# Causal attention and an FP4 feed-forward: two-step blocks, column tiles and a new order of quantized slices

### What does this kernel compute?

```python
xn = layernorm(x)                                  # x: (8, 2048, 1024), per batch row
q, k, v = xn @ Wq + bq, xn @ Wk + bk, xn @ Wv + bv # 16 query heads, 4 key/value heads of 64
a = softmax(causal(q k^T / 8)) v
s = (layernorm(a) * ln_g + ln_b) @ Wo + bo

def fp4_quant_dequant(x):                          # blocks of 16 along the last axis
    scale = maximum(max(abs(xb)) / 6.0, 1e-12)
    return GRID[searchsorted(MID, abs(xb / scale))] * sign(xb) * scale

def fp4_linear(x, w):                              # inputs and weights are quantized
    return fp4_quant_dequant(x) @ fp4_quant_dequant(w).T

h = silu(fp4_linear(xn, w_gate)) * fp4_linear(xn, w_up)   # 1024 -> 2816
out = x + s * silu(fp4_linear(h, w_down))                 # 2816 -> 1024
```

### What does the change do?

The attention loop takes two steps at a time: the logits of two later steps and the scores, then `values` for both, then `sums` for both. `values` puts the two heads' 64 columns of V into two column tiles of one bank; `sums` multiplies ones by 256-column pieces of the probabilities in four 32-column tiles. The copies out of PSUM are two instead of four, and `normalize` rearranges the reciprocals with eight small copies. In chunks 0 and 1 the mask for the row maxima is added by extra matmuls in `score` in place of VectorE's addition. The order of the feed-forward becomes G2, G3, D2, G0, D3, G1, D0, D1. Only 32 weight slices (before: all 44 of gate and up) and the x slices of chunks 2 and 3 are quantized ahead of it; the rest is placed in the feed-forward, in the first two G stages by a running count of time (`left`). The normalized input of chunks 0 and 1 is stored as it is, and loaded and quantized during D2 and D3. The diff, cut to its core:

```diff
-PROJ_UNITS = (6, 8, 7, 5)
-ATTN_UNITS = (0, 4, 6, 8)
-
-
-FFN = (("G", 0), ("G", 1), ("D", 0), ("G", 2), ("D", 1), ("G", 3), ("D", 2), ("D", 3))
+PROJ_UNITS = (4, 6, 5, 6)
+ATTN_UNITS = (0, 0, 3, 8)
+NU = sum(PROJ_UNITS) + sum(ATTN_UNITS)
+FFN = (("G", 2), ("G", 3), ("D", 2), ("G", 0), ("D", 3), ("G", 1), ("D", 0), ("D", 1))
...
-    A_p = ps[:, 2048:3072].rearrange("p (h t) -> p h t", t=512)
+    A_p = ps[:, 2048:2560]
+    D_p = ps[:, 2560:2816]
+    O_p = ps[:, 2048:3072].rearrange("p (h t) -> p h t", t=512)
...
 
 
     QU = []
     for c in range(NC):
         w0 = sum(1 for u in QU if u[0] == "w")
         QU += [("w", w0 + i) for i in range(PROJ_UNITS[c])]
-        QU += [("x", c, tq) for tq in range(4)]
+        if c >= 2:
+            QU += [("x", c, tq) for tq in range(4)]
         QU += [("w", w0 + PROJ_UNITS[c] + i) for i in range(ATTN_UNITS[c])]
...
         for i in range(NHC if kind == "G" else 8):
             here = []
+            if (si, i) == (0, 8):
+                for o in range(8):
+                    B_UNITS["O", NC - 1, o] = [(len(QU), ("w", ku))] if o % 2 else []
+                    QU += [("w", ku)] * (o % 2)
+                    ku += o % 2
             if kind == "G":
-                for _ in range(spread(len(D_UNITS), 2 * NHC, gi) if gi < 2 * NHC else 0):
-                    here.append(("w", kw))
-                    kw += 1
-                if 8 <= i < 16:
-                    n = spread(4, 8, i - 8)
+                if si == 1 and i < 8:
+                    here.append(("h", FFN[0][1]) + hu[8 + i][2:])
+                elif 8 <= i < 16:
+                    here += hu[spread(4, 8, i - 8) and (i - 8) // 2:][:spread(4, 8, i - 8)]
                 elif i >= 16:
-                    n = spread(4, 6, i - 16) + (8 if i == NHC - 1 else 0)
-                else:
-                    n = 0
-                here += [("h", c) + hu[c].pop(0) for _ in range(n)]
-                gi += 1
+                    n = sum(spread(4, 6, k) for k in range(i - 16))
+                    here += hu[4 + n:4 + n + spread(4, 6, i - 16)]
+                if si < 2:
+                    left += 12.3 - sum(2.9 + 0.72 * NGROUPS[u[2]][1] for u in here)
+                    first = ku
+                    while ku < len(WUNITS):
+                        nt = 8 if ku < len(GU_UNITS) else D_UNITS[ku - len(GU_UNITS)][2]
+                        if left < 2.9 + 0.72 * nt and (si, i) < (1, NHC - 1):
+                            break
+                        left -= 2.9 + 0.72 * nt
+                        ku += 1
+                    here = [("w", k) for k in range(first, ku)] + here
+            elif si in (2, 4):
+                here += [("x", si // 2 - 1, i)] if i < 4 else hu[8 + 2 * (i - 4):10 + 2 * (i - 4)]
+            elif si == 6 and i < 4:
+                here += hu[8 + 2 * i:10 + 2 * i]
             B_UNITS[kind, c, i] = [(len(QU) + j, u) for j, u in enumerate(here)]
             QU += here
+    X_ORDER = [u[1] for u in QU if u[0] == "x" and u[2] == 0]
...
     def attn_ticks(c, i):
-        return spread(4 * (4 + ATTN_UNITS[c]), NP * n_steps(c), i)
+        return spread(4 * (ATTN_UNITS[c] + (4 if c >= 2 else 0)), NP * n_steps(c) // 2, i // 2) if i % 2 else 0
...
+            if c + 2 < NC:
+                sp.wait_ge(nm_v, 4 * (LN_X[c] + 1))
+                sp.dma_start(out=xq_d[c, :, :, :], in_=XB[c % 2]).then_inc(xq_out[c % 2], 16)
...
-                                kb_t[r, p % 2, kc * 512:kc * 512 + w], start=True, stop=True,
+                                kb_t[r, p % 2, kc * 512:kc * 512 + w], start=True, stop=(kc < c or c >= 2),
                                 tile_position=(64 * h, 0))
+            if kc == c and c < 2:
+                for j in range(2):
+                    for h in range(2):
+                        r = slice(64 * h, 64 * h + 64)
+                        ins = pe.matmul(X_p[:, h, qt * 128:qt * 128 + 128], pm_t[r, 0, j, :], pm_t[r, 1, j, :],
+                                        start=False, stop=(j == 1), tile_position=(64 * h, 0))
             ins.then_inc(x_pe, 1)
...
-        def attend(c, p, s):
+        def values(c, p, s):
...
             for h in range(2):
-                ins = pe.matmul(A_p[:, h, off:512], v_t[:, kt, p % 2, 64 * h:64 * h + 128],
-                                probs[g % 3][:, h, off:512], start=(s == 0), stop=(s == n_steps(c) - 1))
+                pe.matmul(A_p[64 * h:64 * h + 64, off:512], v_t[:, kt, p % 2, 128 * h:128 * h + 64],
+                          probs[g % 3][:, h, off:512], start=(s == 0), stop=(s == n_steps(c) - 1),
+                          tile_position=(0, 64 * h))
+        def sums(c, p, s):
+            g = first_step(c, p) + s
+            off = k_tile(c, s)[1]
+            n = n_steps(c)
+            for f in range(2):
+                lo = max(off, 256 * f)
+                if lo >= 256 * f + 256:
+                    continue
+                last = n - 1 if c > 0 else 1 + 2 * f
+                for h in range(2):
+                    j = 64 * h + 32 * f
+                    ins = pe.matmul(D_p[j:j + 32, lo - 256 * f:256], ones[:, 0:32],
+                                    probs[g % 3][:, h, lo:256 * f + 256], start=(s == 0), stop=(s == last),
+                                    tile_position=(0, j))
             ins.then_inc(av_pe, 1)
...
-                    elif p + 1 < NP:
-                        logits(c, p + 1, s + 2 - n)
-                    if p + 2 < NP:
-                        score(c, p + 2, s)
-                    if s == 1 and p + 1 < NP:
+                for s0 in range(0, n, 2):
+                    for s in (s0, s0 + 1):
+                        if p + 2 < NP and s == s0:
+                            score(c, p + 2, s)
+                        if s + 2 < n:
+                            logits(c, p, s + 2)
+                        elif p + 1 < NP:
+                            logits(c, p + 1, s + 2 - n)
+                        if p + 2 < NP and s > s0:
+                            score(c, p + 2, s)
+                    if s0 == 0 and p + 1 < NP:
                         max_rows(c, p + 1)
-                    attend(c, p, s)
+                    values(c, p, s0)
+                    values(c, p, s0 + 1)
+                    sums(c, p, s0)
+                    sums(c, p, s0 + 1)
...
-            ac.activation(den[0:64, :], A_p[64:128, 0, :], AF.Copy)
-            ac.activation(den[64:128, :], A_p[0:64, 1, :], AF.Copy)
-            ac.activation(num[0:64, :], A_p[0:64, 0, :], AF.Copy)
-            ac.activation(num[64:128, :], A_p[64:128, 1, :], AF.Copy).then_inc(avc_a, 1)
+            ac.activation(den[:, 0:256], D_p, AF.Copy)
+            ac.activation(num, A_p, AF.Copy).then_inc(avc_a, 1)
...
-            if kc == c:
+            if kc == c and c >= 2:
                 d = X_p[:, :, qt * 128:qt * 128 + 128]
                 ve.tensor_tensor(d, d, tri_t.unsqueeze(1).broadcast_to([128, 2, 128]), ALU.add)
...
-            spread_reciprocal(den, den)
+            ve.transpose(tr_t[:, 0:256], den[:, 0:256])
+            ve.drain()
+            ve.reciprocal(rc[:, 0:8], tr_t[:, 0:256].rearrange("p (b k) -> p b k", k=32)[:, :, 0])
+            ve.drain()
+            for h in range(2):
+                for q in range(2):
+                    for f in range(2):
+                        ve.tensor_copy(rc2[64 * h + 32 * q:64 * h + 32 * q + 32, 8 * f:8 * f + 8],
+                                       rc[64 * h + 32 * f:64 * h + 32 * f + 32, 0:8])
+            ve.drain()
+            ve.transpose(den.rearrange("p (b k) -> p b k", k=32), rc2.unsqueeze(2).broadcast_to([128, 16, 32]))
+            ve.drain()
             ve.tensor_tensor(attn[:, p, :], num, den, ALU.mult).then_inc(at_v, 1)
...
                         row_max(c, p + 2, s)
-                    if s == 1:
-                        if p + 1 < NP:
-                            max_cols(c, p + 1)
-                        if p > 0:
-                            normalize(c, p - 1)
+                    if s == 1 and p + 1 < NP:
+                        max_cols(c, p + 1)
+                    if s == 2 and p > 0:
+                        normalize(c, p - 1)
```

More of the change, by code:

```diff
@@ L104, in build_nc @@
     blk_d = nc.inline_tensor(blk.reshape(128, 512), name="blk_c").ap()
+    half = np.arange(128)[:, None] % 64
+    em = [np.arange(128)[None, :] == half + 64 * j for j in range(2)]
+    bm_ = [np.arange(128)[None, :] > half + 64 * j for j in range(2)]
+    hi = np.concatenate([np.where(e, 0x3F80, 0) for e in em] + [np.where(b, 0xF149, 0) for b in bm_], axis=1)
+    hi = hi.astype(np.uint16)
+    pm_d = nc.inline_tensor(np.ascontiguousarray(hi).view(np.float32), name="pm_c").ap()
     cx = contextlib.ExitStack()
@@ L154, in build_nc @@
     rc = mem[:, 51296:51312]
+    rc2 = mem[:, 52760:52776]
     bq_t = mem[:, 51312:51320]
@@ L160, in build_nc @@
     eps = mem[:, 51346:51347]
+    pm_t = mem[:, 52500:52756].bitcast(BF16).rearrange("p (w j m) -> p w j m", w=2, j=2)
```

(143 more changed lines are left out.)

12 lines of the change are left out of this document (2 added, 10 removed).

### What did one profiled run look like?

The page is one execution under the profiler, slowest core; times in us unless marked ns, Lnnn a source line. Parts: engine busy times, 40 slices in busy tenths (PEclk is TensorE's granted clock), DMA queues, the critical chain, the costliest instruction groups (busy, mean ns, idle before and its releaser), DMA issues.

```text
span 3807.8 us, 30990 instructions; the slowest of 8 cores (3795.4 to 3807.8 us)
## 1 busy us (share of the span) xinstructions
PE 3425.9 (90%) x9536; PEld 1470.4 (39%) x9536; DVE 1846.5 (48%) x2946; ACT 806.5 (21%) x1035; POOL 122.2 (3%) x237
## 2 busy tenths in 40 slices
PE   5679988998999989996999959979999889999899
PEld 2234333433334333332444424434444334443344
DVE  4768766876655656652326754671013610135100
ACT  1234233413343133332211211110000100011000
POOL 0010000000000000000000000000000000000000
PEclk9779989999999999998999979989999999999999
DMA  4203301230002200102323313323222232222342
GB/s 127 78 12 126 118 12 67 83 127 12 23 34 83 97 31 1 45 34 97 107 91 120 114 51 126 115 78 119 101 78 78 79 113 107 78 77 79 109 120 90
DMA packets 85185, 307.70 MB, mean 81 GB/s; under 512 B 10144, under 2 KB 10528, under 8 KB 79776
## 3 DMA queue, kind: packets, MB, share of 16 engines
q1 hardware_dynamic: 63392, 236.50, 18.4%
q10 hardware_dynamic: 14976, 46.14, 3.8%
q0 software_dynamic: 6656, 23.07, 1.8%
HBM read 245.91 MB, written 59.77 MB: 80 GB/s over the span
## 4 chain that ended last, share of the span: by engine, by line
PE 76%; DVE 11%; DVEq 5%; issue 4%; ACT 3%; DMA 1%; SPq 0%; ACTq 0%
PE ps L656 28%; PE ps L670 13%; PE ps L562 13%; PE ps L544 7%; PE ps L592 5%; PE ps L605 3%; DVE mem L1005 2%; DVEq L876 2%; PE ps L523 2%; DVE mem L909 2%; PE ps L645 1%; PE ps L548 1%; DVE mem L911 1%; DVE mem L900 1%; PE ps L581 1%
## 5 line engine op out<-in xcount | busy, mean ns | idle before, releaser
L656 PE MATMUL ps<-mem 128*128 128x512 f32 x2816 | 1215.5, 594 | 75.2 <-DVE mem L1110 44.3
L656 PEld LDWEIGHTS ps<-mem 128*128 128x128 f32 x2816 | 537.0, 191 | 753.0 <-issue 753.0
L670 PE MATMUL ps<-mem 128*128 128x512 f32 x1408 | 614.3, 599 | 76.2 <-ACT mem L840 51.9
L562 PE MATMUL ps<-mem 128*128 128x512 f32 (+3 forms) x1280 | 575.1, 575 | 46.7 <-ACT mem L732 46.7
L1005 DVE TENSOR_REDUCE mem<-ps 128x2 f32<-128x1024 f32 (+2 forms) x320 | 339.7, 1062 | 234.1 <-PE ps L523 221.3
L670 PEld LDWEIGHTS ps<-mem 128*128 128x128 f32 x1408 | 270.6, 193 | 419.6 <-issue 419.6
L1110 DVE TENSOR_TENSOR mem<-mem,ps 128x512 f32<-128x512 f32 x88 | 60.4, 688 | 727.2 <-PE ps L656 699.1
L826 ACT ACTIVATE mem<-ps 128x1024 f32<-128x1024 f32 (+1 forms) x320 | 283.4, 896 | 512.7 <-PE ps L548 512.0
L754 ACT ACTIVATE mem<-mem 128x1024 bf16<-128x1024 f32 (+2 forms) x156 | 139.3, 893 | 991.6 <-DVE mem L900 985.9
L544 PE MATMUL ps<-mem 64*128 64x512 f32 (+3 forms) x1280 | 336.2, 603 | 9.0 <-ACT mem L826 4.7
L562 PEld LDWEIGHTS ps<-mem 128*128 128x128 f32 x1280 | 222.7, 198 | 293.7 <-issue 284.4
(11 more groups left out here) (75 smaller groups left out, 1847.4 us busy)
## 6 DMA issues: line engine op xcount, KB each, us to landing
mem<-wgq SPq DMA_DIRECT2D x88, 512.0 KB, 3.7
mem<-wuq SPq DMA_DIRECT2D x88, 512.0 KB, 4.6
mem<-wdq SPq DMA_DIRECT2D x32, 1408.0 KB, 6.6
mem<-wq ACTq DMA_DIRECT2D x32, 512.0 KB, 3.5
mem<-wo ACTq DMA_DIRECT2D x32, 512.0 KB, 3.7
mem<-wg SPq DMA_DIRECT2D x22, 512.0 KB, 3.3
mem<-wu SPq DMA_DIRECT2D x22, 512.0 KB, 3.3
wgq<-mem SPq DMA_DIRECT2D x22, 512.0 KB, 2.7
```

Of the source, the lines that this page charges most:

```text
L562: ins = pe.matmul(A_p[:, h, off:512], v_t[:, kt, p % 2, 64 * h:64 * h + 128], probs[g % 3][:, h, off:512], start=(s == 0), stop=(s == n_st ...
L656: ins = pe.matmul(S_p[gi % 2][:, w, :], GW[gi % 2][:, w, i, :], XB[c % 2][:, i, :], start=(i == 0), stop=(i == 7))
L670: ins = pe.matmul(o_bank(di), DW[di % 2][:, i, :], hq[c % 2][:, i, :], start=(i == 0), stop=(i == NHC - 1))
```

### How long did it take before?

| | before |
|---|---|
| median of 3 runs | 3816.51 us (3809.35 to 3884.53) |
| profiled execution, its own time | 3809.41 us |
| its span (slowest core; all cores 3795.4 to 3807.8) | 3807.8 us |
| TensorE busy in the span | 3425.9 us (90%), 9536 matmul records |
| VectorE, ScalarE, GpSimd busy | 1846.5, 806.5, 122.2 us |
| TensorE busy in 1400 to 1600 us (attention, last chunk) | 183.3 of 200 us |
| mean granted TensorE clock, as a share of full speed | 0.960 |

### What was expected?

The prediction took TensorE to bound attention in the later chunks and the feed-forward, busy 3426 of 3808 us. Its terms, 120 + 96 + 85 - 15 + 25 + 30 = 341 us saved, gave 3476 us, between 3390 and 3570.

### What happened to the run time?

The kernel now needs 6.8% less time.

The changed kernel takes 3597.49 us, median of 4 runs (3557.53 to 3848.73); the ratio to the kernel before is 0.9317, with a 95% interval of 0.9169 to 0.9465. The profiled execution took 3557.53 us, with a span of 3556.0 us on the slowest core against 3807.8 us before: 252 us less.

What follows compares the result with a forecast made beforehand.

Steps and rivals of the forecast that it cites:

- 120 for the products: Attention's value and denominator products: about 110 us saved by column tiles, perhaps 10 us more by pairing the steps.
- Column tiles run side by side: Attention steps: values about 1.0 us, denominators about 0.5 us, saving 0.4 us in each of about 272 full-step equivalents.
- the rival of tiles that run one after another: Attention products: denominators cost another 1.9 us a step, about 515 us, giving about 4110 us; chance of slower 0.06.
- 85 us less waiting in attention: TensorE's waits for row maxima (69.6 and 43.3 us) and the accumulator's copies (46.7 us): about 85 us go.
- 96 us of bursts: Ends of gate stages: spreading the eight-slice bursts removes delays of 44.3 us (next gate group) and 51.9 us (down projections).
- 25 us of DMA waits: Waiting for weights (30.9 us) and like DMA waits: 25 us may go.
- First projections and clock: First projections: fewer stalls there, and in the clock that falls after them, save 30 us.
- The mask on TensorE: First two chunks: the masking matmuls cost perhaps 15 us.

### Why was the prediction right in direction and too large?

It forecast 341 us less and a time of 3476 us, between 3390 and 3570 us. The median came to 3597.49 us, above that range; the profiled execution, at 3557.53 us, lies just inside its upper end, with a span 252 us shorter than before. Faster, by the mechanisms named, was right. The 89 us that are missing from the sum divide in two: attention lost 132 us where the terms for it (120 for the products, 85 for waits, less 15 for the mask) add up to 190 us, and the feed-forward lost 90 us where 121 us (96 and 25) were forecast. The last term, 30 us at the start, came out. Point by point:

- **Column tiles run side by side: right.** The values of two steps took 1.87 us where products of 128 columns took 3.63 us, which rules out the rival of tiles that run one after another. A steady step of the last chunk fell from 3.41 us to 2.78 us: 0.38 us by the tiles (3.16 us with two-step blocks and no tiles), close to the 0.4 us forecast, and 0.25 us by pairing, far more than the 10 us over the kernel that the prediction gave it. That values and denominators were busy 107 us less (575 to 468 us), against 110 us forecast for the tiles, is partly luck: with blocks and no tiles they were busy for 538 us.
- **85 us less waiting in attention: wrong, the step that failed most.** The term was mis-sized: the waits that it named, for row maxima and for copies, fell from 160 to 142 us over the kernel, by 18 us, and 15 of these lie before the first attention stage. The copies' wait went as foreseen, from 46.7 to 0.9 us. But in the four attention stages the scores' wait for row maxima rose from 36 to 80 us, and TensorE's idle time there hardly moved, from 127 to 122 us. A score has one pair of PSUM banks, so the next score has to wait until VectorE has reduced the last one, which takes 1.2 us, and comes in VectorE's order behind normalizations and slices. Blocks and tiles bring TensorE to that wait sooner: the scores waited 28 us with tiles and single steps, 50 us with blocks and no tiles, 80 us with both. The prediction counted the faster steps and the waits as separate terms; they are one. It also put the clock in attention at nothing: the granted clock there fell from 0.98 to 0.92 in the third chunk and from 1.00 to 0.96 in the last.
- **What these come to, as an estimate from the figures above.** 0.63 us in each of 272 full steps (shorter ones counted by their columns) are 171 us, and the copies' wait 46 us; against them stand 40 us more of waiting for row maxima, some 20 us more lost at lower granted clocks (length of each stage times what its clock lacks to 1: 73 us, 53 us before) and 20 us of masking. That leaves 137 us; 132 us were measured.
- **What shows it.** With VectorE reducing 128 columns of a score in place of up to 512, the kernel's span fell from 3550 to 3410 us, and the worth of the column tiles (with the copies and the normalization that go with them) rose from 42 to 79 us (3592 less 3550 with full maxima, 3489 less 3410 with short ones, each the median of one die). Going back to single steps changed the time by about 8 us only, with half the wait of the scores over the kernel (49 us in place of 101 us). Moving the normalization one step later did not help: the span was 3570 us in place of 3556 us, and the wait came back at another score.
- **96 us of bursts and 25 us of DMA waits: the waits went, but new ones came.** The waits that the bursts caused (44.3 and 51.9 us) are gone, and so are 55 us of DMA waits, the 30.9 us for the first weights and 24.3 us for those of the down projections (before: `PE ps L670 <- DMA mem<-wdq: 24.3, 1, 24.3`): 151 us in all. The prediction put at nothing what the slices do where they are moved to: in the first two gate stages VectorE is busy 504 us in place of 402 us, and TensorE waits 33.9 us for its gating and 21.9 us for the gain that follows its last normalization. Those two stages gained nothing after their first weights arrived (736 and 739 us). The 90 us are the wait for these weights and some 60 us behind the two stages, where the down projections no longer wait.
- **First projections and clock: right in size.** The first attention stage starts 30 us earlier. TensorE's waits before it fell from 75 to 44 us, and the granted clock rose there from 0.91 to 0.96 and in the first attention stage from 0.78 to 0.82.
- **The mask on TensorE: right in size.** The extra matmuls are busy for 19.9 us against 15 us.

**The main cause of the measured 252 us** has two parts. Column tiles and two-step blocks (with their copies) save TensorE time in attention; put alone into the kernel before, they brought 102 us. The new places of the quantized slices, with the mask, brought the other 150 us, by subtraction: about 90 us in the feed-forward, where the bursts no longer hold TensorE, about 30 us before the first attention stage, and about 30 us in attention (1010 us with the first part alone, 981 us with all). That attention did not give more is due to the row maxima, as the short reductions show. Left open: how the gain in attention divides between tiles and pairing on the old kernel, where each was not tried alone, and between slices and mask, which no run separates; and how much of the 37 us that the tiles regain with short maxima is the wait itself and how much the clock after it.

### What carries over to other kernels?

When work is taken from an engine that waits for another at regular points, don't add the saved work and the removed waits as separate terms: find the chain that is left (here score, row maximum, next score) and its time per step. Shortening the second engine's answer can be worth more than the faster product: here the short row maxima brought 140 us and the column tiles 42 us. A count of time that fills another engine's slack needs a look at what is due right after the filled stretch.

### What did the hardware show?

Short waits close together can cost more than their length. In the last chunk of the changed kernel, TensorE waits twice at the change of head pairs, and then runs at the lower of its two clock levels (timeline, start and us; L616 is `values`, L570 a score, L585 the row maxima turned around):

```profile
1268.44 1.94 PE L616 MATMUL ps<-mem 128*64 128x512 f32 x8
...
1274.06 0.39 PE L570 MATMUL ps<-mem 64*128 64x512 bf16 x2 [1.48 <-DVE mem L1089]
1276.04 0.45 PE L585 MATMUL ps<-mem 128*128 128x128 f32 x1 [1.59 <-DVE mem L1089]
1276.42 3.25 PE L616 MATMUL ps<-mem 128*64 128x512 f32 x8
```

Behind waits of 1.48 and 1.59 us the same eight records take 3.25 us in place of 1.94 us. It happens again at two later changes of pairs in this chunk (3.26 us at 1378.41 us, 3.25 us at 1480.59 us), but not always: in the third chunk waits of 1.48 and 1.58 us were followed by the upper level (1.73 us at 922.06 us), so the two waits alone do not decide it. In the third attention stage a granted clock of 0.92 means, as an estimate, that 16% of 298 us, some 48 us, ran at half speed, since the lower level (1.2 GHz) is half of the upper (2.4 GHz); with short row maxima that stage is granted 0.99.
